# Graph network kernel: a new order of products and stores for the two node tables of the first stage

### What is the reference?

```python
# layer 0; row = src, col = dst
msg_in = concatenate([x[row], x[col]])           # (E, 256)
h = relu(msg_in @ Wm1 + bm1)                      # = relu(A[row] + B[col])
h = relu(h @ Wm2 + bm2)                           # (E, 256)
messages = h @ Wm3 + bm3
agg = segment_sum(messages, col) / clip(count, 1)
upd = relu(concatenate([x, agg]) @ Wn1 + bn1) @ Wn2 + bn2
x = layernorm(x + x + upd)
# layer 1: segment_max of x[col] @ Wd + x[row] @ Ws + w * ww + bm, an update MLP, layernorm
```

### Which lines change?

B's first group is multiplied, split and stored right behind the second group of A. The other groups of B keep their place in the order of products (group g - 7 behind A's group g), but their stores are issued only when all 13 stores of A have been issued. The tables of the first rows (`ia`, `rel_s`, `near_i`) are made at groups 4, 5 and 6 instead of 8, 9 and 10, and the store of `rel_t` moves from group 10 to group 6. LAG is 7 as before.

```diff
--- before.py
+++ after.py
@@ -211,17 +211,22 @@
 
                 return t[Q * P * g:Q * P * g + size(g) * P, :].rearrange("(p c) f -> p c f", c=size(g))
 
+            def then_b(g):
+
+                if g == 1:
+                    return [0]
+                return [g - LAG] if g > LAG else []
+
+            product_at = [pg for g in range(NG) for pg in [(0, g)] + [(1, b) for b in then_b(g)]]
+            product_at += [(1, b) for b in range(NG - LAG, NG)]
+
             def place(part, g):
 
-                if part == 0:
-                    return g + max(0, g - LAG)
-                return 2 * g + LAG + 1 if g + LAG < NG else NG + g
+                return product_at.index((part, g))
 
             def store_b(eng, g):
                 eng.wait_ge(s_bl, g + 1)
                 eng.dma_start(chunk(bb_t, g), bb_s[:, g % RB, 0:size(g), :, :].rearrange("p c a f -> p c (a f)").bitcast(F32)).then_inc(s_bst[g % RB], 16)
-
-            product_at = {place(part, g): (part, g) for part in range(2) for g in range(NG)}
 
             def tables_pool(pool):
                 pool.memset(diag[:, :], 0.0).then_inc(s_diag, 1)
@@ -274,9 +279,9 @@
                 for g in range(NG):
                     sp.wait_ge(s_a, g + 1)
                     sp.dma_start(chunk(a_t, g), a_s[:, g % RA, 0:size(g), :]).then_inc(s_ast[g % RA], 16)
-                    if g >= LAG:
-                        store_b(sp, g - LAG)
-                for g in range(NG - LAG, NG):
+                    if g == 1:
+                        store_b(sp, 0)
+                for g in range(1, NG):
                     store_b(sp, g)
 
             def tables_pe(pe):
@@ -309,8 +314,8 @@
                 for g in range(NG):
                     pe.wait_ge(s_xl, g + 1)
                     product(0, g)
-                    if g >= LAG:
-                        product(1, g - LAG)
+                    for b in then_b(g):
+                        product(1, b)
                     if g + 2 < NG:
                         turn(g + 2)
                     if g == NG - 1:
@@ -343,11 +348,11 @@
                 high(0)
                 high(1)
                 for g in range(NG):
-                    if g >= LAG:
-                        b_high(g - LAG)
+                    for b in then_b(g):
+                        b_high(b)
                     if g + 2 < NG:
                         high(g + 2)
-                    if g == LAG + 3:
+                    if g == 6:
                         act.wait_ge(s_rel, 2)
                         act.dma_start(rel_t.rearrange("(p a c) -> p a c", a=2, c=T), rel_s[:, :, :]).then_inc(s_mask_st, 16)
                 for g in range(NG - LAG, NG):
@@ -395,21 +400,21 @@
                 dve.wait_ge(s_bm1, 16)
                 for g in range(NG):
                     biased(g)
-                    if g >= LAG:
-                        b_low(g - LAG)
+                    for b in then_b(g):
+                        b_low(b)
                     if g + 2 < NG:
                         low(g + 2)
-                    if g == LAG + 1:
+                    if g == 4:
                         dve.wait_ge(s_edges, 8 * 16)
                         for s in range(U):
                             dve.tensor_copy(ia[:, s, :], src[:, G * s:G * s + G]).then_inc(s_ia, 1)
                         dve.tensor_copy(two_first[:, :], two_i[:, :, 0]).then_inc(s_span, 1)
-                    if g == LAG + 2:
+                    if g == 5:
                         dve.wait_ge(s_span, 2)
                         for c in range(2):
                             dve.tensor_scalar(rel_s[:, c, :], two_i[:, c, :], two_first[:, c:c + 1],
                                               None, ALU.subtract).then_inc(s_rel, 1)
-                    if g == LAG + 3:
+                    if g == 6:
                         dve.tensor_copy(first_f[:, :], tile_first[:, :])
                         dve.tensor_copy(tile_last_f[:, :], tile_last[:, :]).then_inc(s_span, 1)
                         dve.tensor_scalar(near_i[:, :], tile_first[:, 0:U], float(NEAR_ROWS - WIN), None, ALU.min).then_inc(s_rel, 1)
```

### What does the profiler show before the change?

How to read it: one execution, slowest core, us unless ns; L and a number is a source line. 1 busy time by engine, 2 the same in 40 slices (tenths; PEclk the granted TensorE clock), 3 DMA queues, 4 the chain that set the end, 5 groups by cost and what they waited for, 6 DMA issues and landing times. The chain is left out here.

```text
span 2221.3 us, 51257 instructions
## 1 busy us (share of the span) xinstructions
PE 2041.5 (92%) x13488; PEld 1891.0 (85%) x13488; DVE 1527.0 (69%) x3253; ACT 1049.9 (47%) x2627; POOL 1514.3 (68%) x1610
## 2 busy tenths in 40 slices
PE   8799999999999999999798798888899799798998
PEld 8699999999999999999798687777787687687777
DVE  7699999999999999999475454545445545454454
ACT  3588888888888888888465011111111111111111
POOL 4777777777777777776000777777777777777774
PEclk9899999999999999999899555556655755756555
DMA  9855555555555555554232233333333333333332
GB/s 350 278 156 153 156 156 156 156 156 156 156 156 156 156 156 155 156 155 128 77 103 77 79 83 83 84 82 83 82 83 83 85 81 85 84 82 84 83 83 53
DMA packets 191423, 275.64 MB, mean 124 GB/s; under 512 B 42963, under 2 KB 146950, under 8 KB 189830
## 3 DMA queue, kind: packets, MB, share of 16 engines
q0 software_dynamic: 63520, 156.47, 25.4%
q1 hardware_dynamic: 126006, 115.41, 17.7%
q10 hardware_dynamic: 1840, 3.09, 0.4%
HBM read 247.04 MB, written 27.75 MB: 124 GB/s over the span
## 5 line engine op out<-in xcount | busy, mean ns | idle before, releaser
L1454 POOL DMA_INDIRECT ga<-p_t,ia x782 | 743.0, 950 | 410.8 <-issue 211.2
L576 POOL DMA_INDIRECT ga<-a_t,ia x766 | 730.9, 954 | 236.9 <-issue 233.8
L1684 ACT COPY ga<-psum 128x512 f32<-128x512 f32 x196 | 114.6, 585 | 857.1 <-PE psum L1564 857.1
L786 PE MATMUL psum<-wm_hi,h_hi 128*128 128x256 f32 x1564 | 450.3, 288 | 0.6 <-DVE m_lo L1004 0.5
L787 PE MATMUL psum<-wm_lo,h_hi 128*128 128x256 f32 x1564 | 433.4, 277 | 0.0
L788 PE MATMUL psum<-wm_hi,h_lo 128*128 128x256 f32 x1564 | 432.9, 277 | 0.0
L1751 DVE TENSOR_TENSOR_SCAN ga<-rel,ga,psum 128x512 f32<-128x512 bf16 x196 | 250.2, 1276 | 205.9 <-PE psum L1555 199.5
L1573 PEld LDWEIGHTS psum<-bias,ga 128*128 128x128 f32 x1564 | 335.8, 315 | 0.0
L1573 PE MATMUL psum<-bias,ga 128*128 128x64 f32 x1564 | 333.3, 390 | 0.0
L1555 PE MATMUL psum<-diag,ga 128*128 128x128 f32 x782 | 201.3, 406 | 126.2 <-DMA ga<-p_t,ia 125.9
L1555 PEld LDWEIGHTS psum<-diag,ga 128*128 128x128 f32 x782 | 128.6, 202 | 210.4 <-DMA ga<-p_t,ia 190.6
(11 more groups left out here) (177 smaller groups left out, 3201.8 us busy)
## 6 DMA issues: line engine op xcount, KB each, us to landing
rel<-pen_t SPq DMA_DIRECT2D x196, 128.0 KB, 3.0
rel<-rel_t SPq DMA_DIRECT2D x192, 128.0 KB
win<-bb_t SPq DMA_DIRECT2D x384, 64.0 KB
ga<-a_t,ia POOLq DMA_INDIRECT x782
ga<-p_t,ia POOLq DMA_INDIRECT x782
bb_t<-bb_s SPq DMA_DIRECT2D x12, 1024.0 KB, 10.4
a_t<-a_s SPq DMA_DIRECT2D x12, 512.0 KB, 6.7
xa<-in_x SPq DMA_DIRECT2D x50, 64.0 KB, 1.8
```

The lines of the kernel that those rows point to most:

```text
L576: pool.indirect_dma_start(ga[:, s, j, :], None, a_t, bass.IndirectOffsetOnAxis(ap=ia[:, s, j:j + 1], axis=0)).then_inc(s_g[s], 16)
L786: pe.matmul(out, h1_hi[:, q, k, here], wm2_hi[:, k, :], start=(jj == 0 and k == 0), stop=False)
L1454: pool.indirect_dma_start(gp[:, s, j, :], None, p_t, bass.IndirectOffsetOnAxis(ap=ia[:, s, j:j + 1], axis=0)).then_inc(s_g[s], 16)
```

### How fast was the old version?

| | us |
|---|---|
| median of 3 runs (2216.27 to 2222.75) | 2220.28 |
| profiled execution, its own time | 2223.0 |
| its span in the trace | 2221.3 |
| TensorE busy | 2041.5 (92%) |
| VectorE busy | 1527.0 (69%) |
| GpSimd busy | 1514.3 (68%) |
| ScalarE busy | 1049.9 (47%) |

### What was expected?

The prediction took the DMA engines as the limit of the first 80 us: 10 us won on gathers, 4.5 to 5 lost on B, the rest hidden, leaving 2 to 3 us gained; forecast 2218 us, range 2210 to 2226.

### Did it help?

Run time stayed within half a per cent, up by 0.21%.

| | before | changed | ratio, 95% interval |
|---|---|---|---|
| median of 20 runs each, us | 2221.75 | 2225.69 | 1.0021 (1.0014 to 1.0028) |
| span of the trace | 2221.3 | 2223.9 | |

A forecast was written before the change was run, and what follows sets the result against it.

The forecast's parts named there:

- The change lets all of A finish sooner, gathers near 48 us: First stage: first-row loads and all of A finish sooner, so gathers start near 48 us, about 10 us earlier than 57.57.
- A megabyte of B takes 3.3 us in the drain: Stores after A's last: at 423 GB/s less the gathers' 105, a megabyte of B takes about 3.3 us.
- TensorE starts near 70.5: Entry into second stage: B's last split moves from 62.63 to about 69 us, TensorE's start from 65.94 to about 70.5.
- The way from there to the second layer shrinks from 10.06 to 4.5 to 5.5 us: Second stage, TensorE's first matmul to second layer: both tiles in place, about 5.5 us at low clock, 4.5 if it rises earlier.
- The first tile ends another 1 to 2 us ahead, and from there nothing changes: Second layer, starting near 75 us: at full clock its first tile gains 1 to 2 us; later tiles take what they took.
- The way to the other side: Drain of B: gathers take more DMA, a megabyte needs 4.4 us, TensorE starts near 77, time about 2228 us; slower 0.14.

### Why was the prediction wrong?

I forecast 2218 us, 2 to 3 us less than before. The kernel took 2225.69 us, 0.21% more than before: a change as small as I had said, but to the other side.

**The main cause.** The change cost 0.21% because it holds back the stores of B1 to B12 until A's last store is issued. From 35 to 47 us A alone cannot fill the DMA engines: in this gap they moved 234 GB/s where 419 were moved before. And the five buffers of B fill up as the drain begins at 45.40 us. The last group of B is split and so leaves PSUM at 71.58 us instead of 62.63, and TensorE may enter the second stage only then: 75.03 instead of 65.94 us. With the store order alone put back the kernel took 2221.22 us (ratio 0.9999, last split 63.92); with the order alone changed in the kernel before, 2223.41 (1.0010, last split 71.55); with two of the twelve stores let go into the gap, 2219.18 (0.9989, last split 65.89).

**Where the 8.95 us come from.** Up to the last split the changed kernel moved 71.58 us x 334 GB/s = 23.9 MB, the kernel before 62.63 x 356 = 22.3 MB. The 1.6 MB more are gathers: all 16 of the first four tiles (0.13 MB each) are now issued ahead of that moment, where 4 were. At 416 GB/s they cost 3.9 us, which leaves 5.1 us for the gap; the 2.2 MB missing from it give 5.3. No run took the gathers away alone, so this split is an estimate. From 50 to 71.58 us the gathers of GpSimd's queue and the stores of SyncE's together moved 416 GB/s, no more than the 419 of the stretch before the change in which no gather ran. By the Trainium skill, "DMA: Bandwidth & Descriptors", section "Issuing engines are not separate DMA queues", transfers issued by different engines run on the same 16 DMA engines and interleave. The traces agree. So by this estimate the earlier gathers caused a part of the delay that made them useless.

**"The change lets all of A finish sooner, gathers near 48 us": right in direction, some 2.4 us too early.** They start at 50.36, 7.2 us earlier than before and not 10; A's last store, issued at 45.0, took 5.2 us.

**"A megabyte of B takes 3.3 us in the drain": right.** From the split that waited for B1 (51.95) to the last one (71.58) six megabytes took 19.63 us, 3.27 each on average (single ones 2.45 to 4.31).

**"TensorE starts near 70.5": the step that failed.** Two of its terms were mis-sized, both the same way. I let B1, the first of the held groups, land at 49 us; the split that waited for its buffer came at 51.95, 6.5 us after the store's issue: 2.95 us. Five stores of B were put in the queue at once behind A's last, which is the likely reason; no run tests it. And I gave 1.5 us from the last split to TensorE's first matmul, where the kernel before had needed 65.94 - 62.63 = 3.31, as its trace had shown me; it took 3.45: 1.95 us. Together 4.9 us, less 0.4 as the six megabytes took 19.6 us and not the 20 that I had put between 49 and 69: 75.03 instead of 70.5.

**"The way from there to the second layer shrinks from 10.06 to 4.5 to 5.5 us": right, and a little more.** It took 4.31 us without a wait, 5.75 less than before. But little of this is owed to the early gathers: in the kernel before TensorE's last wait for a gather of these two tiles ended at 74.38, so a TensorE that starts at 75.03 would have found them in place there too. With the tables put back, and the first gather at 56.30, it waited for none either (5.11 us from 77.67 to 82.78, all of it at the low clock).

**"The first tile ends another 1 to 2 us ahead, and from there nothing changes": right at its lower end.** A second layer 3.34 us late ended its stage 2.35 us late. So 9.09 us lost, 5.75 won and 1.0 given back make the 2.35 us of this pair of traces. With the two mis-sized terms right (4.9 us) the forecast gain of 2 to 3 us becomes a loss of 2 to 3 us.

**The way to the other side.** I had the late start of TensorE as the danger, but by a megabyte that needs 4.4 us and a start at 77; the megabyte needed 3.3, and the start was late by the other two terms.

**What stays open.** The traces give 2.35 us, and 4.63 for a second trace of the changed kernel, where the runs give 4.7 (3.1 to 6.2). That second trace, and the one with the tables put back, hold a wait of 1.2 us for a group of x in A's rounds. The other three traces in which B's first group (B0) is made and stored early do not, nor do the two without it. The early megabyte in a stretch that already moved 409 GB/s before (20 to 25 us) is a possible reason, but with the old store order the early B0 cost nothing that the runs show, so this is argued, not shown. With the store order alone changed the ratio was 1.0010 and not 1.0021, with overlapping intervals, so whether all of the 0.21% is the order's stays open as well. That more buffers for B would hide the held stores was not tried.

### What carries over to other kernels?

When transfers are put into an order of priority, look at what the DMA engines do while only the first class has work: time that they leave unused there can come back where the postponed class is waited for, as some 5 of the 8.95 us did here by the estimate above. With a ring of buffers, count the stores that have to land ahead of the next stage's entry and start the count at the first one's real landing, not at its issue. A few postponed transfers let into the gap can keep the early start and lose the penalty, as two megabytes did here (0.9989 against 1.0020).

### What did the runs show of the hardware?

At the entry into the second stage the granted clock did not rise at the same moment in every trace. The kernel before waited twice for gathers between its first matmul at 65.94 us and its second layer at 76.00, and entered that layer at the low level; the changed kernel worked without a wait from 75.03 and entered it at 79.34 with the clock up. Stretches of before and then of the changed kernel (clock is the third number from the end; 0.50 is 1.2 GHz, 1.00 is 2.4 GHz):

```profile
76.00:77.00 1.00, 1.00 (x6) 1.00 (x5) 0.69 (x1) 0.81 (x4) 0.69 (x2) 0.50 1.01 325
77.00:78.00 1.00, 1.00 (x8) 1.00 (x8) 0.69 (x1) 1.00 (x5) 0.56 (x2) 0.78 0.90 297
```

```profile
78.00:79.00 1.00, 1.00 (x7) 0.76 (x7) 0.84 (x2) 0.56 (x1) 0.00 (x0) 0.78 0.99 418
79.00:80.00 1.00, 1.00 (x11) 0.98 (x9) 0.43 (x2) 0.78 (x2) 0.00 (x0) 1.00 1.02 426
```

TensorE's first 24 matmuls of the second layer took 3.57 us before (76.00 to 79.57) and 2.85 us in the changed kernel (79.34 to 82.19): 0.7 of the 1.0 us given back. The waits alone do not decide the level, though: with only the tables put back TensorE waited for no gather from 77.67 us on and still entered that layer, at 82.78, at the low level (0.50 from 82 to 83 us, 0.71 from 83 to 84).

And single traces of the same program differed by 1.4 to 2.1 us in the moments of the first 80 us, as much as the effects under study, though the ratios of two sets of runs agreed (1.0021 and 1.0020).
